# Gathers of character features with feature d on partition d div 8, ten a span, in a fused embedding kernel

### What does this kernel compute?

```
chars    = codebook[x_txt]                                # 8 x 512 x 1024
m1       = roll(chars, 1, tokens), first token zero
m2       = roll(chars, 2, tokens), first two tokens zero
trigrams = chars * roll(m1, 1, features) * roll(m2, 2, features)
hdc      = 0.7 * trigrams + 0.3 * chars
txt      = M @ hdc             # M: decay 0.95 ** (t - s) for s <= t, rows divided by their sums
tok      = 2 Re sum_n Cc * exp(dtA * l), l = 0..1023      # 8 x 128 rows of 1024
h        = concat(tok, txt)                               # rows of 1024 features
h        = h + layernorm(h) @ (weight * block_mask).T
out      = h + layernorm(h) @ (dequantised + ortho).T
```

### What was edited?

A block d of 128 features was features 128 d to 128 d + 127; now it is the features p times 8 plus d, for partitions p from 0 to 127. Features d-1 and d-2 of a block are then blocks d-1 and d-2 at the same partitions. One gather of 258 columns serves a block, two more (e = -2 and -1) open a span, and ScalarE keeps a copy of a block for the block two later. The transposes of the first layer's weights and the reading of the rows follow the new order with a stride of 8 features. ScalarE's copy of a token group stands behind the normalised rows, ahead of the last slot. In most tiles VectorE makes the third block's first product ahead of the norm. The token features are split 8 by 128 in place of 128 by 8 (`LY`). `blocks` moves into the space of `zp`.

```diff
-    LA = 7
+    LY = 3
+    GATHERS = KT + 2
...
-            def gather(q, d, par):
-
-                n = KT * q + d
-                if d == 0:
+            def gather(q, e, par):
+
+                if e == -2:
                     pe.wait_ge(hot_ready, q + 1)
-                after(pe, prod_ready, n)
-                pe.matmul(psG[:, 0, 0:CW], cb[:, 1 + d * P:1 + (d + 1) * P], hot[par][:, 1:CW + 1],
-                          start=True, stop=True)
-                pe.matmul(psG[:, 0, CW:2 * CW], cb[:, d * P:(d + 1) * P], hot[par][:, 0:CW],
-                          start=True, stop=True).then_inc(c12_done, 1)
-                after(pe, enc_ready, n)
-                pe.matmul(psG[:, 1, 0:CW], cb[:, 2 + d * P:2 + (d + 1) * P], hot[par][:, 2:CW + 2],
-                          start=True, stop=True).then_inc(c0_done, 1)
+                if e < 0:
+                    after(pe, enc_ready, KT * q)
+                else:
+                    pe.wait_ge(chars_ready, KT * q + min(e + 1, KT))
+                if e > 0:
+                    pe.wait_ge(prod_ready, KT * q + e)
+                if e > 1:
+                    pe.wait_ge(enc_ready, KT * q + e - 1)
+                features = cb[:, 2 + e:2 + e + KT * (P - 1) + 1:KT]
+                pe.matmul(psG[:, e % 2, 0:CW + 2], features, hot[par][:, 0:CW + 2],
+                          start=True, stop=True).then_inc(gathered, 1)
...
-            def layer1(q, i, j, h):
+            def layer1(q, i, j, h, between=lambda k: None):
                 after(pe, h1_ready, 2 * (i - 1) + h + 1)
                 for k in range(KT):
+                    between(k)
...
-            def layer2(i, h, z_cols):
+            def layer2(i, h, z_cols, between=lambda k: None):
...
+            def columns_of(l, rows, k):
+
+                return rows[:, k:KT * (P - 1) + k + 1:KT] if l == 0 else rows[:, k * P:(k + 1) * P]
...
-                                              nat(half * 4 + u)[:, k * P:(k + 1) * P], ident[:, :])
+                                              columns_of(l, nat(half * 4 + u), k), ident[:, :])
...
-            gather(0, 0, 0)
+            for e in range(-2, 1):
+                gather(0, e, 0)
...
-                        gather(q + 1, 4 * (j % 2) + s, (j // 2 + 1) % 2)
-
-                first, w2_turns = (isinstance(g, int) and (g, j) == (0, n) for n in range(2))
-                second = not (first or w2_turns)
+                        par = (j // 2 + 1) % 2
+                        if s == 0 and j % 2 == 0:
+                            if first:
+                                gather(q + 1, -2, par)
+                                gather(q + 1, -1, par)
+                        else:
+                            gather(q + 1, 4 * (j % 2) + s, par)
+
+                def late_slot(k):
+                    if k == 2 and kind == "text" and j % 2 == 0:
+                        gather(q + 1, 0, (j // 2 + 1) % 2)
+
+                def next_slot(k):
+                    n = next_span(g, j)
+                    if k == 6 and n is not None:
+                        gather(n, -2, j // 2)
+                        gather(n, -1, j // 2)
...
-                    layer1(0, 1, 1, 0)
+                    layer1(0, 1, 1, 0, late_slot)
                 elif second:
-                    layer1(q, i, j, 0)
+                    layer1(q, i, j, 0, late_slot)
...
-                    layer2(i - 1, 1, (z_hi, z_lo))
+                    layer2(i - 1, 1, (z_hi, z_lo), next_slot)
+                elif w2_turns:
+                    next_slot(6)
...
-            def gathered(n):
-
-                act.wait_ge(c12_done, n + 1)
-                after(act, prod_ready, n)
-                act.activation(c1s[:, :], psG[:, 0, 0:CW], ACT.Identity, scale=cs[:, 8:9]).then_inc(c1_ready, 1)
+            def keep_chars(q, e):
+
+                act.wait_ge(gathered, GATHERS * q + e + 3)
+                if e > 0:
+                    act.wait_ge(prod_ready, KT * q + e)
+                else:
+                    after(act, prod_ready, KT * q)
+                act.activation(chars[:, (e + 2) % 3, :], psG[:, e % 2, 0:CW], ACT.Copy).then_inc(chars_ready, 1)
...
-                act.activation(hrow[j].rearrange("p (a b) -> p a b", a=KT), h_rows[0][:, :, j % 2, :], ACT.Identity,
+                act.activation(hrow[j].rearrange("p (b a) -> p b a", a=KT),
+                               h_rows[0][:, :, j % 2, :].rearrange("p a b -> p b a"), ACT.Identity,
...
-                        gathered(KT * (q + 1) + d)
+                        for e in range(-2 if isinstance(g, int) and g == j == 0 and d == 0 else d, min(d + 1, KT - 2)):
+                            keep_chars(q + 1, e)
...
-                if not tile01:
-                    if not ahead:
-                        slot_in(3)
-                    slot_out(3)
...
+                if not tile01:
+                    if not ahead:
+                        slot_in(3)
+                    slot_out(3)
+                if next_span(g, j) is not None:
+                    for e in (-2, -1):
+                        keep_chars(next_span(g, j), e)
...
+            def first_product(q, d):
 
                 n = KT * q + d
-                dve.wait_ge(c1_ready, n + 1)
-                dve.tensor_tensor(prod[:, :], c1s[:, :], psG[:, 0, CW:2 * CW], ALU.mult).then_inc(prod_ready, 1)
+                dve.wait_ge(chars_ready, KT * q + min(d + 1, KT - 1) + 1)
+                after(dve, enc_ready, n)
+                dve.scalar_tensor_tensor(out=prod[:, :], in0=psG[:, (d - 1) % 2, 1:CW + 1], scalar=cs[:, 8:9],
+                                         in1=chars[:, d % 3, :], op0=ALU.mult, op1=ALU.mult)\
+                    .then_inc(prod_ready, 1)
...
+            def encode(q, d, par, i, between=lambda s: None, begun=False):
+
+                n = KT * q + d
+                if not begun:
+                    first_product(q, d)
                 between(0)
                 dve.wait_ge(prod_ready, n + 1)
-                dve.wait_ge(c0_done, n + 1)
-                dve.scalar_tensor_tensor(out=prod[:, :], in0=prod[:, :], scalar=cs[:, 9:10], in1=psG[:, 1, 0:CW],
-                                         op0=ALU.add, op1=ALU.mult).then_inc(enc_ready, 1)
+                if d < KT - 2:
+                    dve.wait_ge(chars_ready, KT * q + d + 3)
+                else:
+                    dve.wait_ge(gathered, GATHERS * q + d + 3)
+                dve.scalar_tensor_tensor(out=prod[:, :], in0=prod[:, :], scalar=cs[:, 9:10],
+                                         in1=psG[:, d % 2, 2:CW + 2], op0=ALU.add, op1=ALU.mult)\
+                    .then_inc(enc_ready, 1)
...
-                rows = hrow[j].rearrange("p (a b) -> p a b", a=KT)
-                dve.scalar_tensor_tensor(out=rows, in0=h_rows[1][:, :, j % 2, :], scalar=rowscale[:, col:col + 1],
+                rows = hrow[j].rearrange("p (b a) -> p b a", a=KT)
+                low_rows = h_rows[1][:, :, j % 2, :].rearrange("p a b -> p b a")
+                dve.scalar_tensor_tensor(out=rows, in0=low_rows, scalar=rowscale[:, col:col + 1],
...
-                        encode(q + 1, 4 * (j % 2) + s, par, i)
+                        encode(q + 1, 4 * (j % 2) + s, par, i, begun=begun)
...
+                    first_product(q + 1, 4 * (j % 2) + 2)
...
-                    slot_in(2)
+                    slot_in(2, ahead)
```

More of the change, by code:

```diff
@@ L92, in fusion_kernel @@
         ones = sb("ones", [P, P], F32)
-        blocks = sb("blocks", [P, P], F32)
         decay = sb("decay", [P, CW], F32)
+        chars = sb("chars", [P, 3, CW], F32)
         cb = sb("cb", [P, D + 2], F16)
@@ L99, in fusion_kernel @@
         hot = [sb(f"hot{n}", [P, CW + 2], F16) for n in range(2)]
-        c1s = sb("c1s", [P, CW], F32)
         prod = sb("prod", [P, CW], F32)
@@ L131, in fusion_kernel @@
         zp = sb("zp", [P, 2, LOGS, H2], F32)
+        blocks = zp[:, 0, 0:2, :].rearrange("p a b -> p (a b)")
         psT = ps("psT", [P, 2, HD], F32)
@@ L191, in fusion_kernel @@
         w_lo = [sem("w1_lo_ready"), sem("w2_lo_ready")]
-        hot_ready, c12_done, c0_done = sem("hot_ready"), sem("c12_done"), sem("c0_done")
-        c1_ready, prod_ready, enc_ready, scanned = (
-            sem(n) for n in ("c1_ready", "prod_ready", "enc_ready", "scanned"))
+        hot_ready, gathered, chars_ready = sem("hot_ready"), sem("gathered"), sem("chars_ready")
+        prod_ready, enc_ready, scanned = (sem(n) for n in ("prod_ready", "enc_ready", "scanned"))
         hi_ready, lo_ready, tok_copied = sem("hi_ready"), sem("lo_ready"), sem("tok_copied")
@@ L234, in makes, with next_span @@
             return "text" if q < 2 * NB else "token" if q < 2 * NBT else None
+        def next_span(g, j):
+            if not isinstance(g, int):
+                return 2 * g + j // 2 + 2 if j % 2 == 1 else None
+            q = 2 * g + j // 2 + 2
+            return q if j % 2 == 1 and q < 2 * NB else None
         def group_of(g, j):
@@ L525, in tile @@
```

(47 more changed lines are left out.)

### What did one profiled run look like?

One profiled execution on the slowest core, in us unless ns is written; L12 is line 12 of the kernel. 1 busy time (PEld: TensorE's weight loads), 2 busy tenths in 40 slices (PEclk: granted clock), 3 DMA queues, 4 the chain that ended last, 5 costly groups with the idle time before them and its releaser, 6 DMA issues.

```text
span 1006.6 us, 14602 instructions
## 1 busy us (share of the span) xinstructions
PE 941.6 (94%) x4658; PEld 468.6 (47%) x4658; DVE 699.1 (69%) x1549; ACT 457.1 (45%) x780; POOL 369.8 (37%) x492
## 2 busy tenths in 40 slices
PE   3385789999999999999999999999999999999997
PEld 2152444444544554454445445454545444444443
DVE  6978978877687678758866877787887544444342
ACT  3775554444444444535444444444444545454421
POOL 2860079993480084029105700848492000000000
PEclk9998699999999999999999999999999999999999
DMA  8841132224224222322332342323232363323512
GB/s 254 285 129 42 24 69 63 69 63 89 63 72 107 60 70 63 68 63 68 75 97 47 83 89 63 68 63 69 63 63 63 63 116 74 63 63 72 118 42 63
DMA packets 184553, 81.46 MB, mean 81 GB/s; under 512 B 171840, under 2 KB 175040, under 8 KB 184512
## 3 DMA queue, kind: packets, MB, share of 16 engines
q1 hardware_dynamic: 184512, 80.94, 34.3%
HBM read 18.00 MB, written 20.97 MB: 39 GB/s over the span
## 4 chain that ended last, share of the span: by engine, by line
PE 83%; DVE 9%; ACT 3%; issue 2%; SPq 1%; DMA 1%; DVEq 0%; ACTq 0%
PE psA L405 13%; PE psA L404 13%; PE psA L403 13%; PE psB L419 13%; PE psB L421 13%; PE psB L420 13%; PE psT L438 3%; DVE s L831 1%; PE psG L395 1%; PE psG L390 1%; PE psG L392 1%; DVE w_lo L801 1%; DVE tok L909 1%; DVE hrow L977 1%; ACT z L611 1%
## 5 line engine op out<-in xcount | busy, mean ns | idle before, releaser
L403 PE MATMUL psA<-w_hi,s_hi 128*128 128x512 f16 x640 | 243.5, 380 | 2.6 <-DVE w_lo L801 2.5
L405 PE MATMUL psA<-w_hi,s_lo 128*128 128x512 f16 x640 | 243.6, 381 | 0.0
L404 PE MATMUL psA<-w_lo,s_hi 128*128 128x512 f16 x640 | 243.5, 380 | 0.0
L419 PE MATMUL psB<-w_hi,z_hi 128*128 128x512 f16 x624 | 237.1, 380 | 2.2 <-DVE w_lo L801 2.2
L420 PE MATMUL psB<-w_lo,z_hi 128*128 128x512 f16 x624 | 237.0, 380 | 0.0
L421 PE MATMUL psB<-w_hi,z_lo 128*128 128x512 f16 x624 | 237.0, 380 | 0.0
L611 ACT ACTIVATE z<-hrow,row_mean 128x1024 f32<-128x1024 f32 x80 | 91.9, 1148 | 174.2 <-DVE row_mean L958 106.4
L581 ACT ACTIVATE s_hi<-s 128x256 f16<-128x256 f32 x160 | 66.1, 413 | 146.2 <-DVE s L831 144.4
L576 ACT ACTIVATE c1s<-psG,cs 128x256 f32<-128x256 f32 x128 | 59.8, 467 | 127.3 <-PE psG L392 127.0
L819 DVE TENSOR_TENSOR prod<-c1s,psG 128x256 f32<-128x256 f32 x128 | 53.0, 414 | 79.8 <-ACT c1s L576 79.6
L1305 POOL TENSOR_TENSOR zg<-zp,ones 128x80 f32<-128x80 f32 x16 | 5.8, 363 | 274.8 <-PE psT L438 274.7
(11 more groups left out here) (209 smaller groups left out, 1300.3 us busy)
## 6 DMA issues: line engine op xcount, KB each, us to landing
out<-hrow SPq DMA_DIRECT2D x39, 512.0 KB, 3.3
tok<-in_L_attn_weight SPq DMA_DIRECT2D x8, 512.0 KB, 6.2
tok<-in_L_ffn_w_ortho SPq DMA_DIRECT2D x6, 512.0 KB, 4.2
w_hi<-in_L_ffn_base_packed SPq DMA_DIRECT2D x1, 2048.0 KB, 10.5
s<-in_L_attn_mask SPq DMA_DIRECT2D x3, 512.0 KB, 7.4
z_parts<-in_L_attn_mask SPq DMA_DIRECT2D x3, 512.0 KB, 6.4
idx<-in_x_txt SPq DMA_DIRECT2D x8, 129.0 KB, 3.2
idx<-in_x_txt SPq DMA_DIRECT2D x8, 128.0 KB, 3.2
```

Of the source, the lines that this page charges most:

```text
L403: pe.matmul(psA[:, h, :], hi, wh, start=(k == 0), stop=False)
L404: pe.matmul(psA[:, h, :], hi, wl, start=False, stop=False)
L405: mm = pe.matmul(psA[:, h, :], lo, wh, start=False, stop=(k == KT - 1))
L419: pe.matmul(psB[:, h, :], z_cols[0][:, k, :], wh, start=(k == 0), stop=False)
```

### What were the times without the change?

| what | before |
|---|---|
| time, median of three runs (lowest to highest) | 1008.65 us (1006.93 to 1009.1) |
| profiled execution: time, span | 1008.34 us, 1006.6 us |
| TensorE busy | 941.6 us (94%) |
| VectorE busy | 699.1 us (69%) |
| ScalarE busy | 457.1 us (45%) |
| GpSimd busy | 369.8 us (37%) |
| share of TensorE in the chain that ended last | 83% |

### What did the forecast say?

The prediction took TensorE to bound the kernel where the change acts: 1008.65 us less 21 us for gathers and 1 us ahead of 150 us, about 987 us. Range 983 to 995 us.

### Did it help?

Faster: a run takes 0.93% less time than it did.

The kernel after took 997.28 us (median of five runs, 997.04 to 1002.44), the kernel before 1008.65 us in the same five rounds. The ratio is 0.9907 with a 95% interval of 0.9893 to 0.9922. The medians lie 11.4 us apart, and the interval puts the gain at 8 to 11 us; 22 had been forecast.

What follows compares the result with a forecast made beforehand.

Steps and rivals of the forecast that it cites:

- 22 had been forecast: Whole kernel: 21 us won from gathers from 150 us on, plus 1 us ahead of 150 us.
- what the gathers save: From 150 us on: ten matmuls in place of 24 per span of eight blocks, 36 us down to 15, removing 21 us.
- reading the rows with a stride in ScalarE and VectorE should cost little: Row reads in the new feature order: claimed to cost little, with no size given.
- both engines have slack: From 150 us on: ScalarE's eight copies a span and VectorE's changed first product fit in spare time; VectorE 76 of 100 us busy.
- The weight load with a stride: Gathers' weights, every eighth column: at four times 98 ns, 140 gathers lose 25 us, about 1012 us; slower given 0.06.
- VectorE's first product of the third block ahead of the norm: Moved product in the tiles: changes who waits on VectorE and ScalarE, with TensorE expected to notice nothing.
- Ahead of 150 us about 1 us: Before 150 us: gathers two blocks ahead win 1 to 2 us, slower product and strided weight turns take some back; 1 us counted.

### Why the forecast gave twice the gain

**What bounds the kernel.** The forecast took TensorE for the bound from 150 us on, so that its instructions cost their spacing. That was right for what the gathers save. In the timelines, the issues of the same store in two successive batches of the loop lie 463.64 - 371.96 = 91.7 us apart before and 450.65 - 362.00 = 88.7 us when only VectorE's row read is put back in the old order: 3.0 us for two spans, 1.5 us a span, as forecast (14 matmuls less at 0.11 us). The changed kernel itself takes 458.86 - 368.97 = 89.9 us, 1.2 us more, which is what TensorE loses at the two places of a batch where a gather waits for VectorE (0.57 and 0.66 us in the batch looked at).

**Where it failed.** The step was "reading the rows with a stride in ScalarE and VectorE should cost little": a term put at nothing, right behind the remark that both engines have slack. No row priced that read. VectorE's half of it is the main cause of the shortfall: VectorE's operation on a row's 1024 features went from a median of 1.28 us to 2.00 us, once a tile, and with this one read back in the old order the kernel took 986.69 us instead of 997.28, 10.6 us less, which is the missing half (9.6 us when each is taken against the kernel before in its own rounds, 1007.63 and 1008.65 us). So without VectorE's strided read the change wins 20.9 us, near the 22 that were forecast, and that read gives half of them back. The kernel before with both strided reads and nothing else took 1019.25 us against 1007.63: 11.6 us slower, with the old gathers.

**Why slack on average did not help.** VectorE was busy for 76 of 100 us before and 80 after, an average over four tiles of a batch. In one batch of the loop the busy time in the first two tiles was, before and after (windows; stretch, length, then busy time and count of PE, PEld, DVE, ACT and POOL, then clock, DMA share and GB/s):

```profile
370.00:392.00 22.00, 22.00 (x109) 10.54 (x108) 19.29 (x35) 9.22 (x16) 19.15 (x18) 1.00 0.23 59
392.00:415.00 23.00, 23.00 (x115) 11.15 (x114) 16.67 (x41) 10.12 (x19) 0.00 (x0) 1.00 0.46 100
```

```profile
368.00:390.00 22.00, 22.00 (x104) 10.16 (x102) 19.33 (x34) 9.64 (x16) 20.61 (x19) 1.00 0.25 57
390.00:412.00 22.00, 21.16 (x101) 9.99 (x101) 18.21 (x43) 10.54 (x18) 0.17 (x1) 1.00 0.33 76
```

In the first stretch VectorE was busy for 19.3 of 22 us, beside GpSimd, and it carries its lateness into the second. Before the change, VectorE's first product of a span's fifth block started there at 391.33 and took 0.40 us, and the gather that waits for it started at 392.48: 0.75 us to spare.

```profile
391.33 0.40 DVE L819 TENSOR_TENSOR prod<-c1s,psG 128x256 f32<-128x256 f32 x1
...
392.48 0.27 PE L390 MATMUL psG<-hot,cb 128*128 128x256 f16 x1
```

Each of VectorE's row reads takes that much more, and the tile is to be 0.7 us shorter besides. In the changed kernel the product ended at 390.32 and the gather started at 390.42, 0.57 us late. With VectorE's read in the old order the product ended at 382.87 and the gather started at 382.99, with nothing to spare and nothing lost:

```profile
382.40 0.47 DVE L862 SCALAR_TENSOR_TENSOR prod<-psG,cs,chars 128x256 f32<-128x256 f32 x1
...
382.99 0.28 PE L404 MATMUL psG<-hot,cb 128*128 128x258 f16 x1
```

**ScalarE.** That it had slack was right as far as the runs go: its read went from 1.14 to 2.08 us, and with VectorE's read already in the old order, putting ScalarE's back as well gained nothing (986.68 against 986.69 us). ScalarE's put back alone was not measured.

**The other steps.** The weight load with a stride, which the forecast named as the strongest way to a slower kernel, took 144 ns and not the 390 that would have cost 25 us; the matmul before it covers it. VectorE's first product of the third block ahead of the norm was expected to go unnoticed; with it back behind the norm the changed kernel took 1000.82 us, its interval overlaps that of the changed kernel, and most of the difference lies in a stretch that the edit doesn't touch, so that is neither shown nor refuted. Ahead of 150 us about 1 us was expected: the first store of rows was issued at 143.59 us before, at 143.26 after, and at 142.56 with VectorE's read in the old order, so that term was about right once the read was no longer strided. These are single executions, and with the third block's product back behind the norm TensorE was already 3.8 us later at the first gather of the second span, ahead of all that this edit touches; an agreement within 1 us in that stretch may be luck.

### What carries over to other kernels?

A new layout is paid for wherever it is read again: price each operation whose access order changes, as carefully as the one that the layout serves. When the engine that sets the pace is to be sped up, look at the fullest stretch of the next engine and at the time between a product's end and the start of what waits for it; an average of 76% busy can hide a tile without slack. Of two engines that both read with the stride, the one with room took 0.94 us more a tile at no cost by itself, and the one without room cost 10 us with 0.73.

### What did the runs show of the hardware?

- The operations that read 1024 half-precision elements of a row, 512 bytes apart in place of runs of 128: ScalarE 1.139 to 2.080 us, VectorE 1.277 to 2.003 us (medians of 40). The Trainium skill, "SBUF — State Buffer", section "Door 1: The DMA port swizzle", says that consecutive accesses to the same 16-byte line of SBUF get full bandwidth, and that each access that crosses to a new line pays a penalty. The trace agrees in direction, with factors of 1.83 and 1.57; no run here varied the stride.
- Loading weights whose columns lie 16 bytes apart, in place of side by side: 98 to 144 ns for 128 columns (medians).
- VectorE's difference of two operands in SBUF, 0.42 us at its median, took 2.56 us beside a GpSimd operation that reads SBUF, and ended 0.27 us after it:

```profile
385.57 1.21 DVE L1026 SCALAR_TENSOR_TENSOR z_parts<-z,z_parts 128x1024 f16<-128x1024 f32 x1
386.70 2.56 DVE L893 TENSOR_TENSOR s_lo<-s,s_hi 128x256 f16<-128x256 f32 x1
```

```profile
385.61 3.38 POOL L1386 TENSOR_TENSOR Yb<-Y,ones 64x1024 f32<-64x1024 f32 x1
389.05 1.12 POOL L1387 COPY Yb<-Y 64x1024 f32<-64x1024 f32 x1
```

  The Trainium skill, "SBUF — State Buffer", section "Who interferes with whom", says that such an instruction with two inputs in SBUF contends with a GpSimd instruction that reads SBUF, since both use one read interface. The trace agrees, and it fits that VectorE's fullest tile is the one in which GpSimd makes its token group, in the kernel before too, where the low part of the normalised rows took 2.67 us at 386.90 (1.23 at its median).
